# First graph's row normalisation and value products in two halves of rows

**Profile.** How to read it: one execution, slowest core, us unless ns; L and a number is a source line. 1 busy time by engine, 2 the same in 40 slices (tenths; PEclk the granted TensorE clock), 3 DMA queues, 4 the chain that set the end, 5 groups by cost and what they waited for, 6 DMA issues and landing times.

```text
span 275.8 us, 4910 instructions; the slowest of 8 cores (275.0 to 275.8 us)
## 1 busy us (share of the span) xinstructions
PE 255.2 (93%) x1438; PEld 237.8 (86%) x1438; DVE 174.9 (63%) x511; ACT 110.3 (40%) x201; POOL 121.6 (44%) x136
## 2 busy tenths in 40 slices
PE   5999999999999999999999999799999999889920
PEld 5988798899998899998988999799989989879910
DVE  2648725255664325666458977648855948995795
ACT  2543324633464422574523057423453842134020
POOL 2295026651099400194602619971150792421461
PEclk9999999999999999999999999999999999979985
DMA  5996009533001100000020000000000000000302
GB/s 168 268 313 186 1 6 286 187 88 87 0 2 21 64 2 1 0 4 0 0 89 0 0 0 4 0 2 0 0 2 2 1 2 0 1 2 0 114 28 87
DMA packets 8697, 13.94 MB, mean 51 GB/s; under 512 B 736, under 2 KB 7136, under 8 KB 8672
## 3 DMA queue, kind: packets, MB, share of 16 engines
q1 hardware_dynamic: 8240, 13.05, 15.6%
q10 hardware_dynamic: 432, 0.59, 0.7%
HBM read 12.06 MB, written 1.57 MB: 49 GB/s over the span
## 4 chain that ended last, share of the span: by engine, by line
PE 77%; issue 7%; DVE 6%; POOL 4%; DMA 2%; ACT 1%; DVEq 1%; ACTq 0%; POOLq 0%
PE ring L714 13%; PE ring L716 13%; PE ring L715 13%; PE score L715 7%; PE score L714 7%; PE score L716 7%; PE ring L770 3%; PE ring L771 3%; PE ring L774 3%; PE ring L895 2%; DMA xres<-in_x 2%; PE ring L788 1%; POOL d_lo L402 1%; PE ring L820 1%; POOL w_lo L438 1%
## 5 line engine op out<-in xcount | busy, mean ns | idle before, releaser
L408 POOL TENSOR_TENSOR td<-td,adjt 128x512 f32<-128x512 f32 x13 | 16.7, 1299 | 64.2 <-ACT td L535 64.2
L402 POOL TENSOR_TENSOR d_lo<-td,d_hi 128x512 fp32r<-128x512 f32 (+1 forms) x22 | 30.3, 1396 | 21.7 <-ACT d_hi L564 21.7
L714 PE MATMUL ring<-w_hi,ht_hi 128*128 128x384 f32 x96 | 32.9, 342 | 0.0
L716 PE MATMUL ring<-w_hi,ht_lo 128*128 128x384 f32 x96 | 32.8, 342 | 0.0
L715 PE MATMUL ring<-w_lo,ht_hi 128*128 128x384 f32 x96 | 32.6, 340 | 0.0
L714 PE MATMUL score<-ht_hi,mix 128*128 128x256 f32 (+2 forms) x96 | 31.3, 326 | 0.0
L715 PE MATMUL score<-ht_lo,mix 128*128 128x256 f32 (+2 forms) x96 | 31.1, 324 | 0.0
L716 PE MATMUL score<-ht_hi,mix 128*128 128x256 f32 (+2 forms) x96 | 30.9, 322 | 0.0
L1287 DVE TENSOR_TENSOR mix<-ring,mix 128x512 fp32r<-128x512 f32 x24 | 15.8, 688 | 23.4 <-ACT mix L511 23.2
L714 PE MATMUL ring<-hl_hi,d_hi 128*128 128x386 f32 x84 | 28.7, 342 | 1.5 <-DVE hl_lo L1294 1.5
L716 PE MATMUL ring<-hl_hi,d_lo 128*128 128x386 f32 x84 | 28.5, 340 | 0.0
(11 more groups left out here) (178 smaller groups left out, 635.8 us busy)
## 6 DMA issues: line engine op xcount, KB each, us to landing
w_stage<-in_w SPq DMA_DIRECT2D x7, 576.0 KB, 4.5
adjt<-in_adjt SPq DMA_DIRECT2D x2, 1024.0 KB, 7.6
xres<-in_x SPq DMA_DIRECT2D x6, 192.0 KB, 8.0
vec<-in_vec SPq DMA_DIRECT2D x1, 960.0 KB, 9.9
out<-xres SPq DMA_DIRECT2D x1, 768.0 KB, 3.9
out<-xres SPq DMA_DIRECT2D x4, 192.0 KB, 2.3
adjt<-in_w SPq DMA_DIRECT2D x1, 576.0 KB, 8.7
vec<-in_vec SPq DMA_DIRECT2D x1, 576.0 KB, 10.4
```

Of the source, the lines that this page charges most:

```text
L402: pool.tensor_tensor(d_lo[:, J, 0:w], td[:, J, 0:w], d_hi[:, J, 0:w].bitcast(F32), ALU.subtract).then_inc(weight_lo, 1)
L408: pool.tensor_tensor(td[:, J, 0:S], td[:, J, 0:S], adjt[s % 2][:, J, :], ALU.mult).then_inc(weight_done, 1)
L714: pe.matmul(dst, a[0], b[0], start=start, stop=False)
L716: return pe.matmul(dst, a[1], b[0], start=False, stop=stop)
```

**Timings so far.**

| what | us |
|---|---|
| time, median of 3 runs | 277.92 (277.73 to 278.26) |
| the profiled execution's own time | 277.34 |
| its span, slowest core (core 7); all cores | 275.8; 275.0 to 275.8 |
| PE busy | 255.2 (93% of the span) |
| DVE busy | 174.9 (63%) |
| ACT busy | 110.3 (40%) |
| POOL busy | 121.6 (44%) |

**Task.**

```python
h = jnp.maximum(_layernorm(x, axis=-1), 0.0)
x = x + _L0_gnn_ref(h, adj, ...)     # two layers l of attention
...
    m_left = jnp.einsum('bsh,oh->bso', h, W_left[l])
    m_right = jnp.einsum('bsh,oh->bso', h, W_right[l])
    ...
    h_lin = jnp.einsum('bsh,oh->bso', h, W_lin[l]) + b_lin[l]
    ctx = jnp.matmul(attention, h_lin)
```

**Modification.** The scale of the first graph's rows is made in two chains on VectorE, of blocks 0 and 1 and then of blocks 2 and 3; the small operations of each are interleaved with other work: moments of later blocks, low parts of the first value weights (no longer on GpSimd), low parts of the first half's features. ScalarE norms block 0 ahead of rounding the value weights, and rounds weights and features in turns. TensorE runs 14 warm-up matmuls instead of 26, transposes blocks 0 and 1, makes their value products, runs 4 filling matmuls, and only then transposes blocks 2 and 3 and makes their value products. `ml` of the first graph waits for the low parts of its weights chunk by chunk.

In the diff the body of `first_values` is cut: it is the same as before, for one pair of blocks a call.

```diff
@@ -34,7 +34,7 @@
 NC = H // P
 VW = H + 2
 DW = S + P
-WARM_UP = 26
+WARM_UP = 14
 ROOT_H = float(H) ** -0.5
 MIN_N = 256
 
...
 def ring_jobs():
 
-    order = [("t", 0, k) for k in range(NC)]
+    order = []
...
+        half_scaled = sem("half_scaled")
...
             pool.wait_ge(xhat_ready_dve, NB - 1)
-            for k in range(NC):
-                pool.wait_ge(first_w_hi, k + 1)
-                pool.tensor_tensor(w_lo[:, 2, k, :], stage_of(2)[:, k, :], w_hi[:, 2, k, :].bitcast(F32),
-                                   ALU.subtract).then_inc(first_w_lo, 1)
             split_w(0)
             split_w(1)
             values_lo(0, "hl", hl_hi[0], hl_lo[0])
@@ -602,15 +599,16 @@
             act.activation(pt[:, 3, 0:P], minus_r[:, :].bitcast(F32), ACT.Copy)
             act.wait_ge(x_loaded[0][0], 16)
             act.dma_start(stage_of(2)[:, 1, :], w_in[0, 2, P:2 * P, :]).then_inc(first_w_loaded[1], 16)
+            act.wait_ge(half_scaled, 1)
+            act.activation(xhat[:, 0, :], xres[0][:, 0, :], ACT.Identity,
+                           scale=pre_rs[:, 0:1], bias=pre_nb[:, 0:1]).then_inc(xhat_ready, 1)
             for k in range(NC):
                 act.wait_ge(first_w_loaded[k], 16)
                 act.activation(w_hi[:, 2, k, :], stage_of(2)[:, k, :], ACT.Copy).then_inc(first_w_hi, 1)
-            pre_norm(0, xhat)
-            for k in range(NC):
                 act.wait_ge(half_full, max(2, k + 1))
                 act.activation(ht_hi[0][:, k, 0:S // 2], first_half(0, k), ACT.Relu).then_inc(half_hi, 1)
             for k in range(NC):
-                act.wait_ge(ring_full, max(2, k + 1))
+                act.wait_ge(half_full, NC + max(2, k + 1))
                 act.activation(ht_hi[0][:, k, S // 2:S], first_half(1, k), ACT.Relu).then_inc(ht_hi_done, 1)
...
-                if (what, q) == ("t", 0):
-                    return
...
             def mix_keys(s, name, slot):
-                wait_weight(s, slot)
+                if (s, name) != (0, "ml"):
+                    wait_weight(s, slot)
                 if name == "ml":
 
                     for k in range(NC):
+                        if s == 0:
+                            pe.wait_ge(w_lo_done, k + 1)
...
-            def first_values():
-
-                for pair, hi_done, lo_done in (((0, 1), half_hi, half_lo), ((2, 3), ht_hi_done, ht_lo_done)):
-                    for k in range(NC):
...
+            def first_values(half):
+
+                pair = (2 * half, 2 * half + 1)
+                hi_done, lo_done = ((half_hi, half_lo), (ht_hi_done, ht_lo_done))[half]
...
 
             def context(q, bs=range(NB)):
 
@@ -877,26 +877,24 @@
                                 (vh[:, source, :], vl[:, source, :]), n == 0, n == len(terms) - 1)
                     m.then_inc(ring_full, 1)
 
-            def transposes(s):
+            def transposes(s, halves=range(1)):
 
                 src = xfirst1 if s == 1 else xhat
 
-                order = range(NB) if s in (2, 3) else (1, 0, 2, 3) if s == 0 else (1, 2, 0, 3)
+                order = range(NB) if s in (2, 3) else ((1, 0), (2, 3))[halves[0]] if s == 0 else (1, 2, 0, 3)
                 for b in order:
                     if s in (2, 3) or b == 0:
                         pe.wait_ge(xhat_ready, xhat_number(s, b))
                     else:
                         pe.wait_ge(xhat_ready_dve, (NB - 1) * (prenorms(s) - 1) + b)
                     for k in range(NC):
-                        if b == order[0]:
+                        if b == order[0] and s > 0:
                             wait_bank("t", s, k)
                         dst = (first_half(b // 2, k)[:, (b % 2) * P:(b % 2 + 1) * P] if s == 0 else
                                bank("t", s, k)[:, b * P:(b + 1) * P])
                         m = pe.transpose(dst, src[:, b, k * P:(k + 1) * P], ident[:, :])
-                        if s == 0 and b == order[1]:
-                            m.then_inc(half_full, 1)
                         if b == order[-1]:
-                            m.then_inc(ring_full, 1)
+                            m.then_inc(ring_full if s > 0 else half_full, 1)
 
             def edge_left(s, J, ks):
 
@@ -977,8 +975,12 @@
 
             for n in range(WARM_UP):
                 pe.matmul(score[3][:, 0:P], ident[:, :], below[:, :], start=True, stop=True)
-            transposes(0)
-            first_values()
+            transposes(0, [0])
+            first_values(0)
+            for n in range(4):
+                pe.matmul(bank("hl", 0, 3)[:, 0:P], ident[:, :], below[:, :], start=True, stop=True)
+            transposes(0, [1])
+            first_values(1)
             for s in range(4):
                 mix_keys(s, "ml", 0)
                 if s == 3:
@@ -1050,9 +1052,9 @@
                 for _ in chain_of_steps:
                     pass
 
-            def rsqrt(y):
-
-                u, t, p = uvar, nt, q2
+            def rsqrt(y, g=slice(0, NB)):
+
+                u, t, p = uvar[:, g], nt[:, g], q2[:, g]
                 yield from steps(dve.tensor_scalar(y.bitcast(I32), u.bitcast(I32), -0.5, RSQRT_GUESS, ALU.mult, ALU.add))
                 yield from steps(dve.tensor_tensor(t, y, y, ALU.mult))
                 yield from steps(dve.tensor_tensor(t, t, u, ALU.mult))
@@ -1088,19 +1090,19 @@
             def block_moments(b, stats_done):
                 return mark(dve_block_moments(b, stats_done))
 
-            def row_scale(rs, nb, eps, ready):
-
-                yield from steps(dve.tensor_scalar(uvar, var, eps, RSQRT_SCALE, ALU.add, ALU.mult))
-                yield from rsqrt(rs)
-                dve.scalar_tensor_tensor(nb, mean, -1.0, rs, ALU.mult, ALU.mult).then_inc(ready, 1)
+            def row_scale(rs, nb, eps, ready, g=slice(0, NB)):
+
+                yield from steps(dve.tensor_scalar(uvar[:, g], var[:, g], eps, RSQRT_SCALE, ALU.add, ALU.mult))
+                yield from rsqrt(rs[:, g], g)
+                dve.scalar_tensor_tensor(nb[:, g], mean[:, g], -1.0, rs[:, g], ALU.mult, ALU.mult).then_inc(ready, 1)
 
             def pre_scale(stats_done):
                 dve.wait_ge(dve_chain, block_moments(NB - 1, stats_done))
                 yield from row_scale(pre_rs, pre_nb, 1e-5, pre_scaled)
 
-            def pre_norm(s, dst):
-
-                for b in range(1, NB):
+            def pre_norm(s, dst, bs=range(1, NB)):
+
+                for b in bs:
                     dve.tensor_scalar(dst[:, b, :], xres[s % 2][:, b, :], mean[:, b:b + 1], pre_rs[:, b:b + 1],
                                       ALU.subtract, ALU.mult).then_inc(xhat_ready_dve, 1)
 
@@ -1389,13 +1391,58 @@
                 link(ins)
 
             dve.wait_ge(const_done, CONSTANTS)
-            finish(pre_scale(first_stats(0)))
-            pre_norm(0, xhat)
-            for k in range(NC):
+            def landed_stats(b):
+
+                dve.wait_ge(x_loaded[0][b], 16)
+                return block_stats(b, xres[0])
+
+            def first_w_low(k):
+
+                dve.wait_ge(first_w_hi, k + 1)
+                dve.tensor_tensor(w_lo[:, 2, k, :], stage_of(2)[:, k, :], w_hi[:, 2, k, :].bitcast(F32),
+                                  ALU.subtract).then_inc(first_w_lo, 1)
+
+            def half_low(k):
+
                 dve.wait_ge(half_hi, max(2, k + 1))
                 dve.scalar_tensor_tensor(ht_lo[0][:, k, 0:S // 2], first_half(0, k), 0.0,
                                          ht_hi[0][:, k, 0:S // 2].bitcast(F32), ALU.max, ALU.subtract
                                          ).then_inc(half_lo, 1)
+
+            def follow(scaling, count_of_steps):
+
+                for _ in range(count_of_steps):
+                    next(scaling)
+
+            landed = landed_stats(0)
+            block_moments(0, landed)
+            landed = landed_stats(1)
+            dve.wait_ge(dve_chain, block_moments(1, landed))
+            scaling = row_scale(pre_rs, pre_nb, 1e-5, half_scaled, slice(0, 2))
+            follow(scaling, 6)
+            landed = landed_stats(2)
+            follow(scaling, 1)
+            last_landed = landed_stats(3)
+            follow(scaling, 1)
+            block_moments(2, landed)
+            finish(scaling)
+            pre_norm(0, xhat, [1])
+            dve.wait_ge(dve_chain, block_moments(3, last_landed))
+            scaling = row_scale(pre_rs, pre_nb, 1e-5, pre_scaled, slice(2, NB))
+            follow(scaling, 3)
+            first_w_low(0)
+            follow(scaling, 2)
+            first_w_low(1)
+            follow(scaling, 1)
+            half_low(0)
+            follow(scaling, 1)
+            first_w_low(2)
+            follow(scaling, 1)
+            half_low(1)
+            follow(scaling, 1)
+            half_low(2)
+            finish(scaling)
+            pre_norm(0, xhat, [2, 3])
             for k in range(NC):
                 dve.wait_ge(ht_hi_done, max(2, k + 1))
```

(21 more changed lines are left out.)

**Estimate beforehand.** TensorE was taken to wait for VectorE's chain in the first 30 us, then run full; of 1.3 us gained at the second pair, 0.6 would remain: 277.92 - 0.6 = 277.3 us, range 276.5 to 278.8.

**After the run.** Change in run time: +1.7%.

The changed kernel takes 282.19 us (median of 6 runs, 281.81 to 284.08) against 278.0 us (277.6 to 278.28) for the kernel before: a ratio of 1.0166, 95% interval 1.0133 to 1.0199. It is slower, where it was forecast faster.

What follows compares the result with a forecast made beforehand.

Steps and rivals of the forecast that it cites:

- The first half is scaled about 1.9 us earlier, at 8.7 us: First graph's first half: its scaling chain on VectorE was to end near 8.7 us, 1.9 earlier than 10.61.
- The second pair's products start 1.3 us earlier (15.4 us): First graph's blocks 2 and 3: value products were to start at about 15.4 us, 1.3 ahead of 16.75.
- VectorE's queue: Up to the first graph's last norm: small operations, weight parts, feature parts and norms add up to about 14.5 us.
- GpSimd's run is some 2 us later and meets VectorE's norms, so that 0.3 to 1.0 us of the gain is left: Ahead of mr: GpSimd's run ends near 26.7 us, meeting second graph's norms; of 1.3 us gained, 0.3 to 1.0 stays.
- The rest of the kernel passes on what reaches it: After the wait in mr: the rest is TensorE's and passes the gain on, 277.92 - 0.6 = 277.3 us.
- The way to the slower side: TensorE loses its pace around the first pair, 279.3 us: Around the first pair: 14 warm-up matmuls and gaps slow TensorE, up to 3 us more, about 279.3 us; slower 0.22.

**Why the prediction was wrong.**

The main cause of the 4.2 us: ScalarE and then GpSimd came late with the key weights, so that GpSimd's low parts of the first graph's values (3.65 us) ran beside VectorE's scale of the second graph, a chain of ten small operations. Five of the ten took 0.71 to 0.88 us instead of 0.16 (four beside the value parts, one beside the last weight part), where the kernel before had two or three held. TensorE then waited 2.6 us for VectorE in `mr`, the second key product of the first graph, on every core, and on four of eight cores its clock fell to half afterwards. With these value parts held until VectorE was through, the changed kernel took 278.42 us, 0.6 us more than the kernel before beside it; with the same collision put into the kernel before and nothing else, that one went from 277.81 to 280.59 us.

- **The first half is scaled about 1.9 us earlier, at 8.7 us.** Right in kind, too large: on core 7 that scale ended at 9.50 us, 1.1 us ahead of the 10.61 before. On core 5 the first transposes start at 10.00 us against 11.12.
- **The second pair's products start 1.3 us earlier (15.4 us).** Wrong: 0.7 us later in the median (17.29 against 16.58), and 17.56 us on core 5. The forecast added up VectorE's queue alone. Its own terms, from 8.7 us with 0.26 for each small operation, make 15.1 us and not the 14.5 that it states; VectorE was through at 15.06. It left out TensorE's queue: the first pair's products until 15.33 and then the fillers (four matmuls whose result is unused) kept the transposes waiting until 16.22. Transposes and rounding then took 1.3 us, where 0.9 was allowed. Taking the fillers out, in the kernel with the value parts held back, started that pair 0.8 us earlier on the core compared.
- **GpSimd's run is some 2 us later and meets VectorE's norms, so that 0.3 to 1.0 us of the gain is left.** This is the step that failed most. That the two engines collide was right; how late, where and at what price was wrong. ScalarE rounded the key weights 3.4 us later on core 5 (17.84 against 14.41 us), because the second half's features come first in its order of work and it waited for their transposes; with that rounding put ahead of the second half's features, the changed kernel took 278.91 us. The value parts began 3.4 us later on core 5 (25.00 against 21.59 us) and 4.2 us later on core 7 (25.04 against 20.89). The forecast took from the trace of before that one small operation had been held (0.72 us, up to 24.57 us). It then had GpSimd's run end near 26.7 us and meet the norms, though eight more small operations followed the held one, up to 26.7 us, and lay in the way first. Each small operation beside the run lasted about as long as one of GpSimd's, 0.91 us. The loss allowed for was at most 1.0 us of a gain of 1.3; measured, the second chunk of `mr` started 2.7 us later, 1.9 of them because that scale took longer and 0.8 because it began later.
- **What the traces say of the collision.** Squaring a 128x4 tile took 0.71 us beside GpSimd and 0.16 without it, while the moments, with one input, stayed at 0.53 us beside GpSimd, and the low parts of `ml`, with one input in PSUM, at 1.88 us for three. The chain's first two operations, which have one input, were held as well (0.81 and 0.88 us). The Trainium skill has the rule on the page "SBUF — State Buffer", section "Who interferes with whom": a VectorE instruction with two inputs in SBUF contends with a GpSimd instruction that reads SBUF, and the pair of ports that they share is locked for one of them at a time. The traces agree. The same section says that `tensor_scalar`, which the first two are, can take the shared ports too, in a mode with two ports.
- **The rest of the kernel passes on what reaches it.** Right, and it passed on the loss: +2.7 us at the second chunk of `mr`, and 278.2 against 275.6 us in the median span, taken after the change from the cores whose clock did not fall behind that wait.
- **The way to the slower side: TensorE loses its pace around the first pair, 279.3 us.** The clock did fall, but 20 us later, in a wait that the forecast didn't have, where it costs a core 1.4 us. The danger named is real: 14 warm-up matmuls alone, in the kernel before, brought the clock down on all cores ahead of the first products, and that kernel took 278.63 us against 278.0, a ratio of 1.0027 whose interval starts at 1.0000. In the changed kernel's profiled execution it didn't happen.

The sum by what was measured: 2.7 us of later start in `mr` and 1.4 us of fallen clock make 4.1 of the 4.2 us. It is a sum of typical values, as the kernel's time is that of its slowest core. From the slowest core of the one profile to that of the other (core 7 before, core 5 after) the start is 3.3 us later and the stretch behind it 1.3 us longer; both of these cores have the late fall of the clock near 245 us, which the change didn't bring. That the collision makes most of the loss is shown by two runs that take it out and put it in. The price of the clock is read from the cores of one execution, 1.4 us, and from those of the kernel before with the collision put in, 1.7 us; the run that filled the wait with matmuls doesn't show it, as it gave 280.13 us once and about 281.9 us three times.

**What to carry to other kernels.**

When a change delays one engine's work, lay its new stretch over every other engine's stretch, and look for chains of small dependent operations in it: such an operation costs next to nothing alone (0.16 us here), but beside GpSimd it lasted up to 0.88 us, nearly as long as GpSimd's operation, once per link of the chain. A wait that holds the engine that isn't in a hurry until the chain is through can be worth more than the change: here it brought the loss from 4.2 to 0.6 us. And an order of work for one queue is not costed until the queue of the engine that must run it (here TensorE's: products, fillers, transposes) has been added up too.

**What the hardware showed that was not expected.**

- A wait of TensorE of 2.0 to 2.6 us can bring the clock down to half, but not on every core: with 2.6 us on four of eight, with 2.0 us on three of eight, in the same execution and with waits alike within 0.04 us.
- The fall comes late: on core 5 TensorE was idle from 29.3 to 31.9 us, the granted clock was 1.00 up to 32 us, 0.80 from 32 to 34 and 0.50 from 34 to 36 us, with TensorE fully busy by then.
- After 14 warm-up matmuls with an idle stretch behind them (2.1 to 4.2 us) all eight cores of the kernel before fell, while in the changed kernel, with 2.2 us idle ahead of the transposes on core 5, none did before 30 us. The length of that one idle stretch doesn't settle it: in the run without fillers the two cores that fell had been idle for 0.84 and 1.13 us there, and two with about 2.05 us did not fall.
- A wait of 1.8 us near 240 us, which every core has, is followed by a fall of the clock on some cores in the kernel before too (two of eight); there such a core takes about 0.9 us longer for the stretch from the second chunk of `mr` to the end, and in the changed kernel the one core that fell only there 0.3 us.
- Four predicated copies of 128x128 took 2.59 us beside GpSimd and 0.90 us without it.
